# Another order of work ahead of the two expert loops of a macaron block

**Profile.** How to read it: one execution, slowest core, us unless ns; L and a number is a source line. 1 busy time by engine, 2 the same in 40 slices (tenths; PEclk the granted TensorE clock), 3 DMA queues, 4 the chain that set the end, 5 groups by cost and what they waited for, 6 DMA issues and landing times. The chain is left out here.

```text
span 577.2 us, 10506 instructions
## 1 busy us (share of the span) xinstructions
PE 532.0 (92%) x3318; PEld 470.3 (81%) x3319; DVE 326.3 (57%) x821; ACT 268.6 (47%) x731; POOL 273.6 (47%) x364
## 2 busy tenths in 40 slices
PE   8997879798798999999999999999998998977994
PEld 4786768698687999998999999999997787876884
DVE  5689523347565455564554746546467587523436
ACT  3873334352166264463645535456354562433440
POOL 1648665554058174371743717438142216556440
PEclk9999797898799999999999999999999999989798
DMA  8831222215200101001010010100000501222125
GB/s 288 324 111 37 74 89 76 73 61 158 65 19 0 56 19 57 17 1 55 18 55 18 0 55 18 55 18 0 0 1 0 173 1 56 74 91 82 65 88 186
DMA packets 19401, 37.99 MB, mean 66 GB/s; under 512 B 2864, under 2 KB 10416, under 8 KB 19376
## 3 DMA queue, kind: packets, MB, share of 16 engines
q1 hardware_dynamic: 14960, 25.61, 13.4%
q0 software_dynamic: 4416, 12.06, 6.6%
HBM read 28.49 MB, written 9.18 MB: 65 GB/s over the span
## 5 line engine op out<-in xcount | busy, mean ns | idle before, releaser
L1315 POOL TENSOR_TENSOR s_a<-s_a,rr_a 128x128 f32<-128x128 f32 x64 | 25.6, 400 | 138.3 <-DVE rr_a L1422 138.3
L1362 ACT ACTIVATE s_a<-s_a,mn_a 128x128 f32<-128x128 f32 (+1 forms) x128 | 56.7, 446 | 15.0 <-DVE mn_a L1416 14.9
L179 PE MATMUL bank<-xT_h,area_h 128*128 128x512 f32 x128 | 54.2, 423 | 3.0 <-PEq L1171 3.0
L1412 DVE SCALAR_TENSOR_TENSOR s_a<-bank,cst 128x384 f32<-128x384 f32 x64 | 35.3, 552 | 35.4 <-PE bank L1533 35.1
L521 POOL DMA_INDIRECT xn<-x_normed,tok_i_f x46 | 45.7, 993 | 17.1 <-issue 11.4
L180 PE MATMUL bank<-xT_l,area_h 128*128 128x512 f32 x128 | 51.2, 400 | 0.0
L181 PE MATMUL bank<-xT_h,area_l 128*128 128x512 f32 x128 | 51.1, 399 | 0.0
L527 POOL DMA_INDIRECT y_by_token<-rows_f,place_f x32 | 31.5, 984 | 38.1 <-ACT rows_f L642 35.6
L1355 ACT ACTIVATE qk_a<-bank,bias_a 128x512 f32<-128x512 f32 x32 | 21.9, 684 | 56.4 <-PE bank L181 56.4
L1367 ACT ACTIVATE pT_a<-bank 128x384 f32<-128x384 f32 x64 | 31.1, 487 | 34.3 <-PE bank L1542 33.5
L1404 DVE TENSOR_SCALAR qk_a<-bank,bias_a 128x512 f32<-128x512 f32 x32 | 24.0, 751 | 38.8 <-PE bank L181 38.8
(11 more groups left out here) (176 smaller groups left out, 1709.3 us busy)
## 6 DMA issues: line engine op xcount, KB each, us to landing
area<-in_wqkv SPq DMA_DIRECT2D x8, 768.0 KB, 4.3
xn<-y_by_token SPq DMA_DIRECT2D x12, 256.0 KB, 4.0
w_r<-in_w SPq DMA_DIRECT2D x8, 352.0 KB
area_r<-in_w SPq DMA_DIRECT2D x16, 176.0 KB
x_normed<-xn SPq DMA_DIRECT2D x4, 512.0 KB, 5.6
area<-in_wo SPq DMA_DIRECT2D x8, 256.0 KB, 2.6
x_res<-in_x_in SPq DMA_DIRECT2D x4, 256.0 KB, 4.5
wgu_r<-in_wgu SPq DMA_DIRECT2D x4, 256.0 KB
```

Of the source, the lines that this page charges most:

```text
L179: pe.matmul(psum, lhs[0], rhs[0], start=first, stop=False)
L1362: act.activation(s[b][:, cols], s[b][:, cols], ACT.Exp, bias=mn[:, b, t:t + 1], scale=-1.0, accum_out=rs[:, b, t:t + 1]).then_inc(s_e, 1)
L1412: dve.scalar_tensor_tensor(s[b][:, :], bank[3 + u % 2][:, 0:3 * P], -INV_SCALE, cst[:, C_MASK:C_MASK + 3 * P], ALU.mult, ALU.max).then_inc ...
```

**Starting point.**

| | before |
|---|---|
| device time, median of 3 | 573.96 us (572.65 to 576.14) |
| the profiled execution's own time | 578.98 us |
| its span in the profile | 577.2 us |
| TensorE busy | 532.0 us (92%) |
| VectorE busy | 326.3 us (57%) |
| ScalarE busy | 268.6 us (47%) |
| GpSimd busy | 273.6 us (47%) |
| mean granted TensorE clock | 0.963 |

**Reference program.**

```python
x = x + 0.5 * ffn(layernorm(x))        # 8 experts, top 2, inner 176; shared expert, inner 704
x = x + attn(layernorm(x))             # 16 heads of 128, causal
x = x + 0.5 * ffn(layernorm(x))

def ffn(x):
    g, u = split(x @ shared_gate_up_w.T)
    shared = sigmoid(x @ shared_gate_w.T) * ((silu(g) * u) @ shared_down_w.T)
    top_w, top_i = top_k(softmax(x @ gate_w.T), 2)
    top_w = top_w / sum(top_w)
    ge, ue = split(einsum('th,eih->tei', x, w1))
    ye = einsum('tei,ehi->teh', silu(ge) * ue, w2)
    return einsum('teh,te->th', ye, combine(top_w, top_i)) + shared
```

**Patch.**

- Tables: the pieces of weights have other places and partly another engine for their low half; 6 of them lie between gathers 0, 1, 2 and 4 of the first mixture. Warming matmuls ahead of the first mixture go from 24 and 4 to 20 and 3.
- `shared_up` is called per half chunk and signals each half, so the silu starts on the first half; TensorE's list interleaves the halves with `norm_turn`, `ranks`, `shared_down` and `tile_in`. Products with the first half of the tokens wait per block of features, with the low parts last. The last two `shared_down` of a mixture write to banks of their own.
- Gates come from tanh instead of exp and a reciprocal, through `wts`; two unused activations load tables ahead.
- `tile_experts` and `tiles_of_slots` are earlier on VectorE; three tiles are begun in place of two before the steady steps, with bank 5 used by `up(1)`.
- At the end of the first mixture the adds of tiles 4 to 7 and the last two `shared_out`, and the statistics that follow them, move into the attention.
- The second part of the constants is loaded in two pieces, later.

```diff
-WARM = (24, 4, 8)
+WARM = (20, 3, 8)
...
-POOL_FIRST = {"normed": (2, 3, 5, 6, 7), "assigned": (9, 10, 11), "hot": (12, 13), "gather1": (18,),
-              "gather2": (19,), "gather3": (20, 21, 22)}
-POOL_SECOND = {"normed": (0, 1, 2), "assigned": (3,), "hot": (4, 5)}
-LOWS_FIRST = {"stats1": (1,), "mul0": (4,), "mul6": (8,), "mul7": (14, 15), "mul8": (16,), "out3": (17,)}
-LOWS_SECOND = {"mul7": (6, 7)}
+POOL_FIRST = {"rstd": (3, 4, 5, 6, 7, 8, 10), "gather0": (13,), "gather1": (15,), "gather2": (17,),
+              "gather4": (19, 20, 21)}
+POOL_SECOND = {"rstd": (0, 1, 2), "assigned": (3, 4), "gather1": (5,)}
+LOWS_FIRST = {"xl1": (0,), "ag1": (1,), "ap1": (2,), "TOK": (9,), "EXPERT": (11, 12), "mul7": (14,),
+              "low7": (16,), "low8": (18,), "il0": (22,)}
+LOWS_SECOND = {"mul6": (6,), "mul7": (7,)}
...
# ScalarE
         def shared_silu(c):
-            act.wait_ge(s_up, c + 1)
+            act.wait_ge(s_up, ups(c, 0))
...
-        act.activation(gates[:, 0, :], best2[:, :], ACT.Exp).then_inc(s_exp, 1)
-        act.activation(gates[:, 1, :], lg[:, :, NE], ACT.Exp, scale=-1.0).then_inc(s_exp, 1)
+        act.activation(gates[:, 0, :], best2[:, :], ACT.Tanh, scale=0.5).then_inc(s_exp, 1)
+        act.activation(gates[:, 1, :], lg[:, :, NE], ACT.Tanh, scale=0.5).then_inc(s_exp, 1)
...
# VectorE, the gates
-        link(dve.tensor_scalar(gates_r[:, :, :], gates[:, :, :], 1.0, None, ALU.add))
-        link(dve.reciprocal(gates_r[:, :, :], gates_r[:, :, :]))
-        link(dve.tensor_scalar(gates_r[:, :, :], gates_r[:, :, :], 0.5, None, ALU.mult))
-        link(dve.tensor_tensor(cw2[:, :], gates[:, 0, :], gates_r[:, 0, :], ALU.mult))
+        link(dve.tensor_scalar(wts[:, 1:3, :], gates[:, :, :], 0.25, 0.25, ALU.mult, ALU.add))
+        link(dve.tensor_scalar(wts[:, 0, :], gates[:, 0, :], -0.25, 0.25, ALU.mult, ALU.add))
...
# VectorE, its list from the ranks to the loop
     slots()
     shared_low(5)
+    tiles_of_slots()
     rows_of_slots()
-    gate_weights()
-    tiles_of_slots()
-    for j in range(2):
-        shared_out(j)
-    tokens()
+    shared_out(0)
     shared_mul(6)
     lows_of("mul6")
+    shared_out(1)
+    tokens()
+    lows_of("TOK")
+    tile_experts()
+    lows_of("EXPERT")
+    shared_low(6)
     shared_mul(7)
     lows_of("mul7")
-    shared_low(6)
+    shared_mul(8)
+    tile_low(0, 0)
+    shared_out(2)
     shared_low(7)
-    tile_experts()
-    shared_mul(8)
-    lows_of("mul8")
-    shared_out(2)
+    lows_of("low7")
     shared_low(8)
-    shared_out(3)
-    lows_of("out3")
-    shared_mul(9)
-    tile_low(0, 0)
-    shared_low(9)
+    lows_of("low8")
     tile_low(1, 1)
     inner_mul(0, 0)
+    shared_out(3)
+    shared_mul(9)
+    inner_mul(1, 1, 5)
+    tile_low(2, 0)
+    inner_low(0, 0)
+    lows_of("il0")
+    shared_low(9)
+    tile_low(3, 1)
+    inner_mul(2, 0)
+    inner_low(1, 1)
...
# TensorE, from the ranks to the loop
-    ranks()
-    shared_up(5)
-    shared_up(6)
-    shared_down(0, 0)
-    shared_up(7)
-    slot_tokens()
-    shared_down(0, 1)
-    shared_up(8)
-    shared_up(9)
+    shared_up(5, 0)
+    shared_up(6, 0)
+    ranks()
+    shared_down(0, 0, most)
+    shared_up(6, 1)
+    shared_down(0, 0, rest)
+    shared_up(7, 0)
+    shared_up(7, 1)
+    slot_tokens()
+    shared_up(8, 0)
+    shared_down(0, 1, most)
+    shared_down(0, 1, rest)
+    shared_up(8, 1)
...
     tile_in(0, 0)
-    tile_in(1, 1)
+    shared_up(9, 0)
...
     up(0, 0)
     next_experts(1)
+    shared_up(9, 1)
+    tile_in(1, 1)
     tile_in(2, 0)
-    up(1, 1)
+    up(1, 1, 5)
     next_experts(2)
     inner_turn(0, 0)
+    inner_turn(1, 1)
+    tile_in(3, 1)
+    up(2, 0)
...
-    step(2, 2, 0, False)
-    step(3, 3, 1, False)
+    down(0, 0, False)
+    tile_in(4, 0)
+    up(3, 1)
+    inner_turn(2, 0)
+    down(1, 1, False)
...
# VectorE, end of the first mixture
     norm_apply(dve, after, 0)
-    for h in range(NT // 2 + TOP_K, NT):
-        add(h)
+    later["adds"], later["outs"] = rest_of_adds, rest_of_outs
...
# VectorE, attention
-    norm_stats(dve, n, 1)
+    norm_low(dve, n, 0, (4, 5))
...
+    later["adds"](0)
...
+            if fresh and item == "A3":
+                later["adds"](1)
+                later["outs"]()
+                norm_stats(dve, n, 1)
```

More of the change, by code:

```diff
@@ L230, in norm_turn, with norm_high @@
                         ins.then_inc(s["xt"], 1)
-        def norm_high(act, s, half, banks):
-            for k in range(KD):
+        def norm_high(act, s, half, banks, ks=range(KD)):
+            for k in ks:
                 act.wait_ge(s["xt"], KD * half + k + 1)
@@ L236, in norm_high, with norm_low @@
                                ACT.Copy).then_inc(s["xth"], 1)
-        def norm_low(dve, s, half, banks):
+        def norm_low(dve, s, half, banks, ks=range(KD)):
             cols = slice(half * HALF, (half + 1) * HALF)
-            for k in range(KD):
+            for k in ks:
                 dve.wait_ge(s["xth"], KD * half + k + 1)
@@ L411, in shared_product, with ups @@
                     return bank[2 * (c % 2)][0:LASTW, :]
+                def ups(c, g):
+                    return sum(2 if a % SC < SC - 1 else 1 for a in range(c)) + g + 1
                 def y_buf(j):
@@ L416, in y_buf, with out_bank @@
                     return xn[:, 2 * b:2 * b + 2, :] if b < 4 else rows[:, 2 * (b - 4):2 * (b - 4) + 2, :]
-                def y_count(j):
-                    return 16 * (y_in[Y_BUF[j]] + 1 + Y_BUF[:j].count(Y_BUF[j]))
+                y_counts = [16 * (y_in[Y_BUF[j]] + 1 + Y_BUF[:j].count(Y_BUF[j])) for j in range(NT)]
+                def out_bank(j):
+                    return bank[j - 4] if j >= NT - 2 else bank[6 + j % 2]
                 def pair_added(j):
@@ L462, in _ @@
                                 load_x(j)
-                            sp.dma_start(cst[:, C_DESC:C_N], consts[:, C_DESC:C_N]).then_inc(s_cst2, 16)
+                        if first and q == 2:
+                            sp.dma_start(cst[:, C_DESC:C_MASK], consts[:, C_DESC:C_MASK]).then_inc(s_cst2, 16)
                         if q in xn_out:
@@ L501, in _ @@
                         norm_rstd(pool, n, 0)
+                        lows_of("start")
                     norm_rstd(pool, n, 1)
-                    pool.wait_ge(n["xn"], NT)
-                    lows_of("normed")
-                    pool.wait_ge(s_assigned, 1)
+                    if not first:
+                        pool.wait_ge(n["xn"], NT)
+                    lows_of("rstd")
+                    if not first:
+                        pool.wait_ge(s_assigned, 1)
                     lows_of("assigned")
-                    pool.wait_ge(s_hot, 3)
-                    lows_of("hot")
                     pool.wait_ge(s_xd, 32)
@@ new lines, in inner_silu, with tile_out @@
+                    def inner_silu(m, b, at=None):
+                        act.wait_ge(s_eu, m + 1)
+                        act.activation(he[b][:, :], bank[at or 2 + b][:, 0:IM], ACT.Silu).then_inc(s_es, 1)
+                    def tile_out(m, b):
+                        act.wait_ge(s_ed, m + 1)
+                        if m >= YR:
+                            act.wait_ge(s_yst[m % YR], 16 * ring_uses(m, YR))
+                        act.activation(ye[m % YR][:, :], bank[6 + b][:, 0:D], ACT.Copy).then_inc(s_ye, 1)
@@ new lines, in _ @@
+                    if first:
+                        act.wait_ge(s_gate_in, 16)
+                        act.activation(flat(wg_h[:, :, :]), wg_raw, ACT.Copy).then_inc(s_gh, 1)
+                        highs("wgh")
+                        norm_high(act, n, 0, (0, 1), (0,))
+                        norm_high(act, n, 0, (0, 1), (1,))
+                        highs("xh1")
+                    shared_silu(0)
+                    shared_high(0)
+                    shared_silu(1)
+                    highs("silu1")
@@ L600, in _ @@
+                    norm_high(act, n, 1, (4, 5), (0,))
+                    highs("xh2")
+                    logits_out(0)
+                    norm_high(act, n, 1, (4, 5), (1,))
+                    highs("xh3")
+                    shared_silu(2)
                     shared_high(1)
-                    shared_silu(2)
-                    highs("silu2")
+                    highs("high1")
+                    logits_out(1)
+                    highs("LO1")
                     shared_high(2)
-                    logits_out(1)
@@ L807, in lows_of, with stat_pair, inner_low, inner_mul @@
                             job_low(dve, q, s_wl)
+                    def stat_pair(j):
+                        for a in (j, j + 1):
+                            if first:
+                                dve.wait_ge(s_x[a // 2], 16)
+                            norm_stat(dve, n, a)
                     if first:
-                        dve.memset(token_hot[:, :, :, :].rearrange("p a b c -> p (a b c)"), 0.0).then_inc(s_zero, 1)
                         for a in range(2):
```

(167 more changed lines are left out.)

144 lines of the change are left out of this document (61 added, 83 removed).

**Outcome.** New time over old: 1.0111, so slower.

| | before | after |
|---|---|---|
| device time, median | 573.42 us (570.48 to 578.99, 18 runs) | 580.45 us (576.31 to 585.75, 18 runs) |
| ratio, with 95% interval | 1 | 1.0111 (1.0086 to 1.0136) |
| the profiled execution's own time | 578.98 us | 575.97 us |
| its span, its mean granted clock | 577.2 us, 0.963 | 574.2 us, 0.972 |

The account below looks back on a forecast made before the run. The prediction took TensorE to bound the kernel, 532.0 of 577.2 us busy. Its terms, 6 + 3 + 2.5 + 1 - 3 = 9.5 us less, gave 564.5 us, with a range of 555 to 574 us.

Parts of the forecast that it names:

- Half of 12.8 us of waits ahead of the first loop goes: Before the first expert loop, TensorE's waits for VectorE (5.3 and 4.5 us) and its sequencer (3.0 us) halve: 6 us gained.
- The clock gives back 3 us: From 60 to 170 us the low granted clock costs about 12 us; with fewer gaps a quarter returns, 3 us.
- A third of the gaps of the second lead-in goes: From 480 to 530 us, 7.5 us pass without a matmul; a third of that goes, 2.5 us gained.
- The late adds: Four adds of about 0.5 us leave the stretch ahead of the attention's normalisation; 1 us of gain shows.
- 3 us held back for waits that return elsewhere: Counted against the gain: 3 us for weight halves now between gathers and for waits returning elsewhere.
- The end stays: At the kernel's end nothing changes: the last load of expert results takes 6.69 us and its adds follow.
- The named way to a slower time: GpSimd's weight pieces between gathers delay tiles, low clock lasts into first loop: about 6 us lost, 580 us; chance 0.11 (slower by over 1%).

**Why the prediction was wrong.**

The forecast was 564.5 us; the measured time was 580.45 us, and slower. The main cause of the measured outcome is that the new order puts products of TensorE right behind the conversions that they wait for, where the old order had other products in between. It does so in two places. At the entry of the attention (from its opening transposes to its first product with V) the stage takes 26.9 us in place of 24.3 us, in four traces against four. In the lead-in of the second mixture it takes 57.60 us in place of 53.87 us. The changed kernel was measured twice, at 1.0111 (1.0086 to 1.0136) and 1.0082 (1.0051 to 1.0113) of the time before. With the adds that the change had moved into the attention put back at the end of the first mixture it was at 1.0060 (1.0034 to 1.0086), with the first half of shared chunk 8 alone moved back behind the last `shared_down` of the first half of the tokens at 1.0058 (1.0029 to 1.0088), and with both at 1.0034 (1.0001 to 1.0067). Each single step is hardly clear of the noise; both together are, and take about two thirds of the loss away. The new order does save time elsewhere, but less than this.

- *Half of 12.8 us of waits ahead of the first loop goes, 6 us.* The sum was over the wrong waits. The 3.0 us put down to TensorE's sequencer at the experts' numbers stand at 146.7 to 149.7 us, ahead of the first product of the attention, and the change left 2.9 us of them. The expert tiles start at 54 us and the loop ends at about 126 us (the section on the profile before has it beginning there), so the 5.3 us on the expert product (at 78, 88 and 110 us) lay inside the loop, whose steps the change leaves alone. Ahead of the loop stood only 4.1 of the 4.5 us for a gathered tile. The two waits for VectorE did go from 9.8 to 1.9 us, but others came: TensorE's time without a matmul from the start to the attention, 145.68 - 126.72 = 19.0 us before, was 13.1 us in one trace of the changed kernel and 17.9 us in the other. The stage took 145.68 and 143.04 us in two traces of the old order and 138.26 to 142.32 us in four of the new one, on average 4 us less, what the leaving of the adds brought there included.
- *The clock gives back 3 us.* Over the whole kernel no gain shows: the mean granted clock was 0.968 over 20 executions of the change and 0.975 over four more, and 0.971 and 0.970 before (19 and 23). The 0.90, 0.90 and 0.88 read from the trace of before were partly one execution's bad luck, its mean clock being 0.963. Only at the entry of the attention did the clock rise with the change, from 0.86 to 0.94, in four traces against four, and there the added waits cost more than it gave.
- *A third of the gaps of the second lead-in goes, 2.5 us.* This is the step that failed most, as to its sign. From the first logits to the fifth tile the second lead-in took 57.60 us in place of 53.87 us, both at full clock, and 57.64 us in a second trace. There are three new waits: 1.5 us for the low half of chunk 6, 0.9 us for the second gathered tile, whose transposes now stand just ahead of its product, and 0.6 us for an expert product. Taking only the first away brought 1.3 us of the 3.7 us back. The loop and the work behind it, up to the last matmul, then take 65.4 to 66.9 us in place of 68.9 and 70.1 us, so a large part of the loss is given back. With the change in the second mixture alone the kernel was still at 1.0056 (1.0021 to 1.0091).
- *The late adds, those of tiles 4 to 7 moved into the attention, bring 1 us.* They cost: the entry of the attention grew by 2.6 us, and all that could be won ahead of it was the wait for the normalised tokens, 0.9 us with the adds put back and 0 to 0.8 us without. With the adds put back the entry took 24.69 us again, and the kernel 576.55 us, against 580.45 us in the first measurement of the change and 578.11 us in the second. The work that they take off VectorE ahead of the attention comes back inside it, ahead of the statistics that the second half of the tokens needs.
- *3 us held back for waits that return elsewhere.* The mechanism was right and its size too small: 2.6 us at the entry of the attention and 3.7 us in the second lead-in, 6.3 us together.
- *The end stays.* That held: from the last matmul to the end of the span it was 577.20 - 570.46 = 6.7 us before and 574.16 - 567.58 = 6.6 us after.
- *The named way to a slower time,* GpSimd's pieces between the gathers holding the tiles back, is not needed for the loss in the second mixture, where a single piece stands behind a gather and the kernel was already at 1.0056. In the first mixture it was not tested by itself; that stage as a whole got shorter.

That the forecast of 580 us for a slower kernel met the measured 580.45 us is luck, as it was worked out from another cause. What stays open is the rest of about 0.3% with both edits. It may be the two small waits (0.9 and 0.6 us); the tables of weights, the gates and the warming matmuls were not put back by themselves either. The stages of the eight traces, added up, do not show the loss that the timed executions show, so its full account stays open too.

**What to carry to other kernels.**

When an item of an engine's list is moved up, look at what it leaves behind: if it ran beside a conversion by two other engines (here 0.60 and 0.69 us), the next product now waits for both in full. Work that is put off to a later stage costs nothing only if that stage has no chain of its own through the same engine. Before adding up waits from a profile, look at when each of them ends and which stage it stands in. Compare stages cut at events of the program, at the same clock and over several traces, and compare the profiled execution with the timed ones before believing a difference of half a per cent.

**What the runs showed of the hardware.**

The same gap, in the same order of work, is followed by a low clock in one execution and not in another. The wait of 1.47 us in the first mixture ended at 49.74 us in the first trace of the changed kernel and at 49.83 us in the second. The windows behind it (the granted clock is the third number from the end), first trace, then second:
```profile
51.00:54.00 3.00, 3.00 (x9) 2.33 (x9) 2.72 (x5) 0.87 (x2) 2.74 (x2) 0.50 0.13 46
```
```profile
51.00:54.00 3.00, 2.12 (x11) 1.37 (x9) 3.00 (x6) 1.72 (x4) 2.77 (x3) 1.00 0.15 46
```
In the first, TensorE ran at the lower of its two levels, 1.2 GHz, for the whole window, in the second at 2.4 GHz, and from there to the first expert product the first trace lost 1.6 us to the second (0.1 us ahead at the gap, 56.52 against 55.05 us at the product). The Trainium skill, "TensorE: Matmul & The Clock Gate", Part 1, says that the gate knows only full and half clock, and that its watch on TensorE runs free of the kernel's start, so that the clock changes at other places from run to run. The traces agree with that: 0.50 and 1.00 behind one and the same gap. A single trace is therefore a poor witness of a small change: over 19 executions of the kernel before, the mean clock went from 0.965 to 0.981 and the time from 570.89 to 577.8 us.

At the entry of the attention the clock followed the order of the work instead. The stage had 0.86 in all four traces with the old entry, where all the waiting, 3.0 to 3.4 us, comes ahead of the first product, and 0.94 in all four with the new one, where 2.9 us come there and 3.4 us later in three pieces. Yet the old entry was 2.6 us shorter: the higher clock gave back less than the added waits cost.
